# Routing half B of a mixture-of-experts layer by segments, with one tile pipeline and token-wise result rows

### What is the reference?

```python
def _L3_ffn_ref(x, Wg, bg, W1, b1, W2, b2):
    ...
    logits = jnp.einsum('bsd,de->bse', x, Wg) + bg
    topk_vals, topk_idx = jax.lax.top_k(logits, K)
    topk_w = jax.nn.softmax(topk_vals, axis=-1)
    one_hot = jax.nn.one_hot(topk_idx, n_experts, dtype=x.dtype)
    weights_per_expert = jnp.einsum('bske,bsk->bse', one_hot, topk_w)
    h = jnp.einsum('bsd,edf->bsef', x, W1) + b1
    a, g = jnp.split(h, 2, axis=-1)
    act = jax.nn.silu(a) * g
    expert_out = jnp.einsum('bsef,efd->bsed', act, W2) + b2
    return jnp.einsum('bse,bsed->bsd', weights_per_expert, expert_out)
...
t = t + _L3_attn_ref(_ln_t(t), ...)
t = t + _L3_ffn_ref(_ln_t(t), ...)
x = _from_tokens(t, x)
```

### What does the change do?

Routing goes by three groups, half A, segment 2 and segment 3, each picked, ranked, slotted and sent by itself. Segment 2's rows are normalised by VectorE and no longer by ScalarE. The addresses of the first stretch are worked out earlier, between two blocks of the attention. The loop over tiles is one; the loads of half B's rows still wait for all its sends, and its first two batches (of two tiles each) are turned behind the work of tiles 8 and 9. Down lags by 4. The rows of `y_hbm` are numbered `2 * token + choice`, and a segment's results are one load, all four on SyncE's queue. `keep_busy` counts, which are idle matmuls on TensorE ahead of a wait, change too.

```diff
+GROUPS = ((0, NTH), (NTH, NTH + TPS), (NTH + TPS, NT))
-STARTS = tuple(range(0, FULL, TPS)) + (FULL,) + tuple(range(FULL + 2, TILES, TPS))
+STARTS = tuple(range(0, FULL, TPS)) + (FULL, FULL + 2) + tuple(range(FULL + 4, TILES, TPS))
-INDEXED = (0, FULL, FULL + 6, FULL + 18, TILES)
-TURN_LAG, DOWN_LAG = 3, 5
+LATE_BATCH = STARTS.index(FULL)
+INDEXED = (0, FULL, FULL + 8, FULL + 20, TILES)
+TURN_LAG, DOWN_LAG = 3, 4
...
+def gathered_behind(m):
+    return [q for q in (LATE_BATCH, LATE_BATCH + 1) if m == FULL - 1 + q - LATE_BATCH]
...
         def load_y(eng, s):
-            for k in range(2):
-                there = y_hbm[k * T:(k + 1) * T].rearrange("(p t) c -> p t c", t=NT)
-                eng.dma_start(y_in[s][:, k], there[:, TPS * s:TPS * s + TPS]).then_inc(y_in_sem[s][k], 16)
+            there = y_hbm.rearrange("(p t k) c -> p t k c", t=NT, k=2)
+            eng.dma_start(y_in[s], there[:, TPS * s:TPS * s + TPS]).then_inc(y_in_sem[s], 16)
...
-            load_y(sp, 0)
-            load_y(sp, 2)
+            for s in range(NS):
+                load_y(sp, s)
...
+            def send_group(g):
+                first, end = GROUPS[g]
+                for s in range(first // TPS, end // TPS):
                     wait(pool, normed(3, s))
                 pool.wait_ge(rows_weighted, g + 1)
                 pool.wait_ge(slotted, g + 1)
+                for k in range(2):
+                    for t in range(first, end):
+                        send_row(k, t)
...
-            rows_ready(0)
-            for k in range(2):
-                for t in range(NTH):
-                    send_row(0, k, t)
-            rows_ready(1)
-            for k in range(2):
-                for t in range(NTH):
-                    send_row(1, k, t)
+            for g in range(3):
+                send_group(g)
...
             turn_out3(3)
+            turn_normed(3, 2)
             project3(3)
-            for s in (2, 3):
-                turn_normed(3, s, busy=4)
-                logits(1, s, busy=2)
-            rank(1)
+            logits(1, 2)
+            turn_normed(3, 3, busy=6)
+            logits(1, 3)
+            rank(1, busy=2)
+            rank(2, busy=10)
...
-            for stretch, (first, end) in enumerate(PARTS):
-                for m in range(first, end + DOWN_LAG):
-                    if up_at(stretch, m):
-                        for q in gathered_at(m):
-                            gather(q)
-                        up(m)
-                    if turned_at(stretch, m):
-                        turn_act(m - TURN_LAG)
-                    if down_at(stretch, m):
-                        down(m - DOWN_LAG)
+            for m in range(TILES + DOWN_LAG):
+                for q in gathered_at(m):
+                    gather(q)
+                if m < TILES:
+                    up(m)
+                if TURN_LAG <= m < TILES + TURN_LAG:
+                    turn_act(m - TURN_LAG)
+                if m >= DOWN_LAG:
+                    down(m - DOWN_LAG)
+                for q in gathered_behind(m):
+                    gather(q)
...
+            shifted_logits(1, 2, bg[:])
+            wait(dve, emptied(("lg", 1, 2)))
+            find_top(1)
             finish(3, 3)
-            for s in (2, 3):
-                shifted_logits(1, s, bg[:])
+            pick_first(1)
+            pick_second(1)
+            weigh(1)
+            shifted_logits(1, 3, bg[:])
+            place_slots(1)
+            wait(dve, emptied(("lg", 1, 3)))
+            find_top(2)
+            dve.tensor_tensor(region[2], region[1], chosen_of[1], ALU.add)
+            pick_first(2)
+            pick_second(2)
+            weigh(2)
+            place_slots(2)
...
             def add_y(s):
                 xs = X_tm[:, TPS * s:TPS * s + TPS]
-                dve.wait_ge(y_in_sem[s][0], 16)
-                settle(dve.tensor_tensor(xs, xs, y_in[s][:, 0], ALU.add))
-                dve.wait_ge(y_in_sem[s][1], 16)
-                dve.tensor_tensor(xs, xs, y_in[s][:, 1], ALU.add).then_inc(y_added, 1)
+                dve.wait_ge(y_in_sem[s], 16)
+                settle(dve.tensor_tensor(xs, xs, y_in[s][:, :, 0], ALU.add))
+                dve.tensor_tensor(xs, xs, y_in[s][:, :, 1], ALU.add).then_inc(y_added, 1)
```

More of the change, by code:

```diff
@@ L73, in gathered_at @@
 def gathered_at(m):
[L75 to L92, removed]
+    return [q for q, tiles in enumerate(BATCHED) if not LATE_BATCH <= q <= LATE_BATCH + 1 and
+            max(tiles[0] - (2 if q == LATE_BATCH + 2 else 3), 0) == m]
+def gathered_behind(m):
+    return [q for q in (LATE_BATCH, LATE_BATCH + 1) if m == FULL - 1 + q - LATE_BATCH]
 def psum_groups():
@@ L168, in psum_groups @@
             keys += [("O3", b - 1)]
-    keys += [("OT3", 2), ("O3", B - 2), ("y3", 2), ("O3", B - 1), ("OT3", 3), ("y3", 3),
-             ("LT", 3, 2), ("lg", 1, 2), ("LT", 3, 3), ("lg", 1, 3), ("rank", 1)]
-    for stretch, (first, end) in enumerate(PARTS):
-        for m in range(first, end + DOWN_LAG):
-            if up_at(stretch, m):
-                keys += [("xg", q) for q in gathered_at(m)]
-                keys += [("h", m)]
-            if turned_at(stretch, m):
-                keys += [("at", m - TURN_LAG)]
-            if down_at(stretch, m):
-                keys += [("yy", m - DOWN_LAG)]
+    keys += [("OT3", 2), ("O3", B - 2), ("y3", 2), ("O3", B - 1), ("OT3", 3), ("LT", 3, 2), ("y3", 3),
+             ("lg", 1, 2), ("LT", 3, 3), ("lg", 1, 3), ("rank", 1), ("rank", 2)]
+    for m in range(TILES + DOWN_LAG):
+        keys += [("xg", q) for q in gathered_at(m)]
+        if m < TILES:
+            keys += [("h", m)]
+        if TURN_LAG <= m < TILES + TURN_LAG:
+            keys += [("at", m - TURN_LAG)]
+        if m >= DOWN_LAG:
+            keys += [("yy", m - DOWN_LAG)]
+        keys += [("xg", q) for q in gathered_behind(m)]
     keys += [("cT", 1)] + [("cb", 1, c) for c in range(NS)]
@@ L286, in build @@
         actT = at("actT", 19520, 3, 2, P)
-        y_in = [at(f"y_in{i}", (4160, 5184, 20288, 21312)[i], 2, TPS, P) for i in range(NS)]
+        y_in = [at(f"y_in{i}", (4160, 5184, 20288, 21312)[i], TPS, 2, P) for i in range(NS)]
         ys = at("ys", 22336, RING_Y, P)
@@ L301, in build @@
         token = at("token", 43504, NT)
-        picked = at("picked", 43520, 2, NTH, E8)
+        picked = at("picked", 43520, NT, E8)
         slots = at("slots", 43648, NTH, E8)
@@ L305, in build @@
         slot_f = at("slot_f", 43840, 2, NTH)
-        slot = at("slot", 43856, 2, 2, NTH, dtype=I32)
-        chosen_of = [at(f"chosen_of{i}", 43888 + 8 * i, E8) for i in range(2)]
+        slot = at("slot", 43856, 2, NT, dtype=I32)
+        chosen_of = [at(f"chosen_of{i}", (43888, 43896, 44200)[i], E8) for i in range(3)]
         share = at("share", 43904, E8)
@@ L312, in build @@
         taken = at("taken", 43936, E8)
-        region = [at(f"region{i}", 43944 + 8 * i, E8) for i in range(2)]
+        region = [at(f"region{i}", (43944, 43952, 44208)[i], E8) for i in range(3)]
         origin = at("origin", 43960, E8 + 1)
@@ L437, in build @@
         y_sent = [sem(f"y_sent{i}") for i in range(RING_Y)]
-        y_in_sem = [[sem(f"y_in{i}_{k}") for k in range(2)] for i in range(NS)]
+        y_in_sem = [sem(f"y_in{i}") for i in range(NS)]
         fin_act = sem("finished_by_act")
@@ L456, in normed @@
         def normed(stage, s):
+            if stage == 3 and s >= 2:
+                return normed_dve, 3 * NS // 2 + s
             return normed_dve if s % 2 else normed_act, stage * NS // 2 + s // 2 + 1
@@ L551, in row_of @@
                     return sp.value_load(tile_row[0:1, n:n + 1], min_val=0, max_val=SLOTS - P)
-                at_row = {n: row_of(n) for n in range(first, min(first + 10, end))}
+                at_row = {n: row_of(n) for n in range(first, min(first + 12, end))}
                 sp.wait_ge(rows_sent[stretch], 16 * 2 * NTH)
@@ L690, in _, with send_row @@
             pool.tensor_copy(xn_tm[:, :, P], token).then_inc(tokens_numbered, 1)
[L692 to L700, removed]
+            def send_row(k, t):
+                pool.indirect_dma_start(rows_hbm, bass.IndirectOffsetOnAxis(ap=slot[:, k, t:t + 1], axis=0),
+                                        xn_tm[:, t], None, bounds_check=SLOTS - 1,
+                                        oob_is_err=False).then_inc(rows_sent[t // NTH], 16)
+            def send_group(g):
+                first, end = GROUPS[g]
+                for s in range(first // TPS, end // TPS):
                     wait(pool, normed(3, s))
@@ L727, in _ @@
             xs = X_tm[:, TPS:2 * TPS]
-            pool.wait_ge(y_in_sem[1][0], 16)
-            pool.tensor_tensor(xs, xs, y_in[1][:, 0], ALU.add).then_inc(first_added, 1)
+            pool.wait_ge(y_in_sem[1], 16)
+            pool.tensor_tensor(xs, xs, y_in[1][:, :, 0], ALU.add).then_inc(first_added, 1)
             pool.wait_ge(first_added, 1)
-            pool.wait_ge(y_in_sem[1][1], 16)
```

(168 more changed lines are left out.)

### What did one profiled run look like?

The page is one execution under the profiler, slowest core; times in us unless marked ns, Lnnn a source line. Parts: engine busy times, 40 slices in busy tenths (PEclk is TensorE's granted clock), DMA queues, the critical chain, the costliest instruction groups (busy, mean ns, idle before and its releaser), DMA issues.

```text
span 529.7 us, 9516 instructions
## 1 busy us (share of the span) xinstructions
PE 476.6 (90%) x3194; PEld 419.7 (79%) x3194; DVE 320.4 (60%) x821; ACT 215.2 (41%) x549; POOL 228.8 (43%) x193
## 2 busy tenths in 40 slices
PE   3999999999999999998998799899997878699953
PEld 2699999995899999985787567699797867488832
DVE  5965672575546762486655588735547576387733
ACT  1670000653450002465466266843622215266622
POOL 1605773900007770742326135704237167537652
PEclk9999999999999999998998699999999888799995
DMA  8997004000000002312000000000041211431116
GB/s 303 313 313 272 1 1 150 0 2 0 0 1 2 1 1 97 103 41 88 1 1 1 1 2 0 1 1 2 1 175 55 60 38 52 122 80 53 43 38 217
DMA packets 19182, 34.89 MB, mean 66 GB/s; under 512 B 5250, under 2 KB 14596, under 8 KB 18496
## 3 DMA queue, kind: packets, MB, share of 16 engines
q1 hardware_dynamic: 14528, 28.05, 16.6%
q0 software_dynamic: 2336, 4.46, 2.5%
q10 hardware_dynamic: 2272, 1.77, 1.0%
HBM read 28.97 MB, written 16.45 MB: 86 GB/s over the span
## 4 chain that ended last, share of the span: by engine, by line
PE 75%; DVE 7%; ACT 5%; issue 4%; POOL 4%; DMA 4%; SPq 0%; POOLq 0%; DVEq 0%; ACTq 0%
PE bank L805 20%; PE bank L904 4%; PE bank L768 4%; PE bank L906 3%; PE bank L905 3%; PE bank L774 3%; PE bank L868 3%; PE bank L1109 3%; PE bank L842 3%; PE bank L752 3%; PE bank L1124 2%; PE bank L1261 2%; PE bank L818 2%; PE bank L793 2%; POOL rows_hbm L694 2%
## 5 line engine op out<-in xcount | busy, mean ns | idle before, releaser
L581 POOL TENSOR_TENSOR ring<-band,pw 128x640 f32<-128x640 f32 x54 | 85.0, 1599 | 108.9 <-PE bank L805 91.4
L805 PE MATMUL bank<-ring,G 128*128 128x128 f32 x960 | 107.5, 275 | 0.0
L805 PEld LDWEIGHTS bank<-ring,G 128*128 128x128 f32 x960 | 107.4, 192 | 0.0
L581 DVE TENSOR_TENSOR ring<-band,pw 128x640 f32<-128x640 f32 x42 | 58.5, 1426 | 12.5 <-PE bank L805 12.5
L710 POOL DMA_INDIRECT y_hbm<-ys,y_row x39 | 39.0, 1000 | 26.1 <-ACT ys L1620 13.8
L694 POOL DMA_INDIRECT rows_hbm<-xn_tm,slot x32 | 32.1, 1002 | 41.2 <-DVE slot L2126 32.1
L1305 ACT ACTIVATE A<-bank 128x512 f32<-128x512 f32 x12 | 7.2, 598 | 92.0 <-PE bank L805 92.0
L2266 DVE TENSOR_TENSOR hb<-bank,b 128x512 f32<-128x512 f32 x39 | 26.9, 691 | 17.6 <-PE bank L906 15.0
L1604 ACT ACTIVATE sil<-hb 128x256 f32<-128x256 f32 x39 | 16.3, 418 | 35.0 <-DVE hb L2266 35.0
L1664 DVE COPY A<-bank 128x512 f32<-128x512 f32 x12 | 8.3, 691 | 34.8 <-PE bank L805 34.8
L904 PE MATMUL bank<-W1l,gh 128*128 x39 | 20.2, 518 | 7.0 <-DVE gl L2255 6.0
(11 more groups left out here) (302 smaller groups left out, 1118.5 us busy)
## 6 DMA issues: line engine op xcount, KB each, us to landing
rows_hbm<-in_pad SPq DMA_DIRECT2D x16, 651.8 KB, 16.6
rows<-rows_hbm SPq DMA_DIRECT2D x39, 66.0 KB, 2.0
W1r<-in_W SPq DMA_DIRECT2D x8, 256.0 KB, 3.0
b<-in_b SPq DMA_DIRECT2D x1, 2048.0 KB, 8.1
band<-in_band SPq DMA_DIRECT2D x4, 480.0 KB, 8.2
band<-in_band SPq DMA_DIRECT2D x1, 1920.0 KB, 7.7
W<-in_W SPq DMA_DIRECT2D x1, 1024.0 KB, 4.8
y_in<-y_hbm SPq DMA_DIRECT2D x4, 256.0 KB, 6.8
```

The lines of the kernel that those rows point to most:

```text
L581: return eng.tensor_tensor(ring[:, (layer * NG + g) % RING].rearrange("p k (c w) -> p k c w", c=GC), band[:, g].unsqueeze(2).to_broadcast( ...
L805: ins = pe.matmul(p[:, i * P:(i + 1) * P], G[:, g, kh * B:kh * B + P], ring[:, (layer * NG + g) % RING, kh], start=(kh == 0), stop=(kh == ...
```

### How long did it take before?

| what | value |
|---|---|
| time, median of 3 | 530.64 us |
| profiled execution: own time, span | 531.55 us, 529.7 us |
| TensorE matmul busy in the span | 476.6 us (90%) |
| VectorE, ScalarE, GpSimd busy | 320.4, 215.2, 228.8 us |
| TensorE matmul busy, 425.5 to 452.8 us (first stretch) | 20.79 of 27.30 us, granted clock 0.91 |
| TensorE matmul busy, 452.8 to 510 us (second stretch) | 52.81 of 57.20 us, granted clock 0.94 |
| TensorE matmul busy, 510 to 529.7 us (results) | 5.62 of 19.70 us, granted clock 0.65 |
| sends of rows, scatters of results | 32 of 1002 ns, 39 of 1000 ns |

### What did the forecast say?

The prediction took TensorE's pace, not GpSimd's 1.3 us a send, to bind once the wait almost vanished. Its terms, 4.5 + 2.3 + 0.4 + 1.8 = 9 us off 530.64, gave 521.5 us, range 515.5 to 526.5.

### Did it help?

The kernel now needs 1.7% more time.

The kernel became slower: 539.36 us (median of 4 runs, 537.86 to 540.63) against 530.79 us for the kernel before in the same runs, a ratio of 1.017 with a 95% interval of 1.013 to 1.021. The profiled execution has a span of 537.4 us where 529.7 us stood before.

The account below looks back on a forecast made before the run.

Parts of the forecast that it names:

- the shorter lag: After the last up: down trailing by fewer steps drains the pipeline some 0.4 us sooner.
- TensorE's pace of 1.55 us a step: Tile loop without a refill: TensorE's steady 1.55 us a step binds, not GpSimd's 1.3 us a send.
- Slots of segment 2: Half B's routing: segment 2's slots stand at about 421.5 us, and the first eight sends need only these.
- those of segment 3: Half B's routing: segment 3's slots come later than before, at about 427 us, since VectorE now routes twice.
- The end of the sends: GpSimd: half B's sixteen sends, without a gap, end near 442.4 us, 5 us earlier.
- The first tiles: Start of the tile loop: the first tiles begin about 1.5 us later, so tile 8 goes up near 447.5 us.
- tile 9 would go up at 449.5 to 450: TensorE where half B's tiles begin: tile 9 begins at 449.5 to 450 us, 4.5 us gained.
- The wait: TensorE ahead of tile 9: the wait for half B's rows, ready at about 447.8 us, almost vanishes.
- the pipeline no longer fills anew for the second stretch: TensorE from tile 9 on: seven steps cost 10.9 instead of 13.2 us without a refill, 2.3 us gained.
- Faster loads and additions of the results: End of the kernel: four larger loads in order land sooner and spare the last addition a second wait, 1.8 us.
- The way to be slower that was named: Doubled routing on VectorE delays the last slots by some 6 us: about 532 us; chance of slower 0.03.

### Why was the prediction wrong?

**The main cause.** The kernel grew by 1.7% because the down of a tile was moved from five to four steps behind its up. With five steps restored and all else of the change kept, it took 525.4 us instead of 539.36; with four steps put into the kernel before, and nothing else, that took 538.38 instead of 531.03. The times between the first matmuls of the ups show where, with TensorE's mean granted clock of the stretch, as a share of full speed, in brackets:

| kernel | tile 0 to tile 9, us | tile 9 to tile 38, us |
|---|---|---|
| before | 22.1 (0.92) | 47.2 (0.93) |
| before, with four steps | 23.0 (0.93) | 55.0 (1.00) |
| after | 21.4 (0.84) | 57.0 (1.00) |
| after, with five steps | 17.5 (0.90) | 46.3 (1.00) |
| after, ScalarE's copy ahead of its SiLU | 19.6 (0.82) | 48.1 (1.00) |
| after, expert number read earlier | 18.0 (1.00) | 52.6 (1.00) |

Behind tile 9 the clock doesn't explain it: the kernel after ran there at 1.00 with four steps and with five, and took 57.0 and 46.3 us, and the kernel before took 55.0 us with four steps at a higher clock than the 47.2 with five. Ahead of tile 9 the kernel after also had a lower clock than with five steps, so how much of the 3.8 us there is the lag's alone is not shown. In the kernel before these nine tiles are followed by a wait for half B's rows anyway, and there the lag costs 7.4 us in all and not 14.0.

**How the lag costs.** A down reads a copy that ScalarE makes of the turned tile. ScalarE has one order: SiLU of tile m - 1, then the copy of tile m - 4, and with the lag of four TensorE wants that copy in the very next step. In a slow step of the trace after, the turn ended at 484.45, but the copy ran from 485.43 to 485.80, behind a SiLU of a younger tile that itself waited for VectorE until 485.10; the down started at 486.04. The Trainium skill, page "PSUM — Partial Sum Buffer", section "Engine vs sequencer instructions", says that ScalarE's queue is strictly first in, first out; the trace agrees, as the copy stood ready for 0.98 us and did not pass the SiLU. With the copy put ahead of the SiLU, and the lag still four, the kernel took 528.62 us: 10.7 of the 14.0 us came back.

A second part came on top. TensorE reads the next tile's expert number, by which it finds the weights, behind the down. When the down waits, the read isn't done in the shadow of earlier matmuls any more, and in that step the next up began 1.03 us after the down's start instead of 0.38. With the number read ahead of the turn and the copy still late, that was 0.47 us in such a step, and the kernel took 532.74 us, 6.6 less; some of this can be the higher clock ahead of tile 9.

The waits in the list are not all of it. Between tile 9's up and tile 38's TensorE was idle for 6.6 us with four steps and for 0.7 with five, but also busy for 50.4 us instead of 45.5, with the same matmuls at the same clock. In the trace a first matmul of an up that is on time starts while the down ahead of it still runs (484.67, and 484.90 for the down's end), and one behind a late down doesn't (487.07 and 486.75); matmul ends are modelled. So part of the loss is less overlap, and not slower matmuls: the mean length of that first matmul was 493 ns with four steps and 487 with five.

**The step that failed.** The prediction counted the shorter lag as a gain of 0.4 us in the drain, the emptying of the pipeline after the last up, and said that TensorE's pace of 1.55 us a step would then bind. It priced the lag by the drain at the end alone and did not follow what the down of tile m - 4 waits for. The pace became 1.95 us, and the 38 steps from the first up to the last took 78.3 us where 69.4 had stood. The other parts gained little against that: in the traces of before and after, the way to the first up grew by 1.2 us, these 38 steps by 8.9, and what follows the last up shrank by 2.5.

**The steps up to tile 9.** Slots of segment 2 were put at about 421.5 and those of segment 3 at about 427; they stood at 421.6 and 426.8. The end of the sends was put at 442.4 and came at 443.2; the sum had left out the 1.1 us from the slots to the first send (425.60 to 426.66 before), with which it gives 443.4. The first tiles were to start some 1.5 us later and started 1.2 us later. That tile 9 would go up at 449.5 to 450 failed in the kernel after (454.94): the nine tiles ahead of it took 21.4 us, slowed by the same lag and by a lower clock. With the lag of five, it went up 17.5 us after tile 0 (431.33 to 448.86), against 22.1 us before: 4.6 us gained in place, less the 1.2 us of later start that the kernel after showed. That is 3.4 us and not the 4.5 forecast. The wait did not almost vanish: tile 9 still came 3.76 us behind tile 8, as ScalarE copies its rows only behind the SiLU, copy and scaling of tiles ahead.

**The terms that were too large.** Even with the lag put right the change is worth 5.6 us and not 9. That the pipeline no longer fills anew for the second stretch was to give 2.3 us; from tile 9's up to tile 38's it took 46.3 us against 47.2, so 1.0. The 13.2 us that the prediction read for seven steps of refill were not the refill's alone: the granted clock was 0.75 from tile 9's up to tile 16's, and with one pipeline and five steps, at 1.00, that way still took 12.2 us and not 10.9. Faster loads and additions of the results were to give 1.8 us, with 0.4 more from the drain; from the last up to the end it took 27.0 us with five steps against 28.0 before, so 1.1 of the 1.8, as with five steps nothing comes from the drain. The loads did get faster: each took 3.9 to 6.5 us from issue to landing where 4.5 to 8.3 stood, and the additions of the last segment began 8.8 us after the first load's issue (522.74 to 531.55) instead of 10.1 (513.80 to 523.92). But GpSimd's two additions for segment 1 took until 531.09 and held up TensorE's turning of that segment and all behind it.

**The way to be slower that was named.** It was late slots, by the doubled routing on VectorE, about 6 us late, and about 532 us in all. They came at 426.8 us, 1 us later than before, and the sends still ended 4.3 us earlier. The kernel became slower, and by more, for another reason.

### What carries over to other kernels?

A lag in a software pipeline is not only fill and drain: it is the slack that each in-order engine has between two stages. Before it is cut, follow one item through every queue that it crosses and see what stands ahead of it there; if a younger item's work does, either keep the lag or put the older item's copy first. When a change bundles a rearrangement with a changed constant, run the constant by itself: here one number decided between 1.7% slower and 0.8% faster.

### What did the runs show of the hardware that had not been expected?

A wait on TensorE cost more than its length where a register read followed: in one slow step the down came 0.34 us late, and 0.65 us more were added between its start and the next up (1.03 against 0.38 us). With the read moved ahead the kernel took 6.6 us less, of which a part may be the clock's, and the gap behind a late down was 0.47 us. In the list of waits this stood as "issue" ahead of the up, 4.5 us in 17 cases, and not as a wait for any engine.
